# Making the cross term's left factor on GpSimd, and splitting one run of tiles sooner

## The chip, the cores and the metric

The kernel runs on one core of a Trainium2 chip. The metric is the device time of one execution, in microseconds (us). The engines named below are TensorE (PE, the matrix engine; PEld is its weight load), VectorE (DVE), ScalarE (ACT), GpSimd (POOL) and SyncE (SP, which here only issues transfers). Their instruction streams run side by side and meet at semaphores.

## What is computed

```python
def reference(x, adj, L0_gnn_h):            # x, h: 8192 x 128, adj: 8192 x 8192, all float32
    h = maximum(layernorm(x), 0.0)
    return x + (1.0 - 0.1) * (adj @ h) + 0.1 * L0_gnn_h
```

Nearly all the work is the product adj @ h: an 8192 x 8192 matrix times an 8192 x 128 one.

## The kernel before, in words

The output is made in 16 **blocks** of 512 rows. A block sums 64 **tiles** of 128 in the contracted direction. Four tiles of `adj` make a **unit** of 1 MB, which one transfer brings to SBUF (`load_unit`, L218); a ring holds eight units. The matrix `h` is made once, from `x`, in eight **groups** of eight tiles: 512 KB of `x` are transposed on PE (`turn`, L330), VectorE takes the statistics and works out scale and shift (L489 to L540), ScalarE takes the square root (L424) and writes the normalised tiles (L429), which come out in `plain_h` or `early_h`.

A product can be made in two ways. The ten tiles listed in `PLAIN` (0, 4, 8, 15, 25, 32, 36, 46, 50, 57) always use the full float32 product (L347), which shows as two records of the matrix engine. The other 54, listed in `SPLIT`, are handled in **chunks** of three with both factors split into a leading and a trailing part, and three products in a faster format: cross (L354), leading (L364), trailing (L373). The left factors of these are `h1_sb` (ScalarE, L435, a rounded h/4096), `h2_sb` (VectorE `trailing_h`, L545, h - 4096 h1) and `e_sb`, which is 4096 (h - 4097 h1). VectorE makes the difference in `cross_h` (L550) from `h1_sb` and `early_h`, and GpSimd multiplies it by 4096 (`scaled_cross_h`, L277). The right factors of a chunk: ScalarE writes `lead` (PSUM, L465) and `a1_sb` (L470), VectorE writes `d_sb` (L580) and one third of `a2_sb` (L588), and GpSimd the other two thirds of `a2_sb` (L299). In the chunks listed in `POOLED` (5, 8, 11, 14, 17) GpSimd also writes two thirds of `a1_sb` (L288) and one third of `a2_sb` in place of two, and VectorE takes two thirds of `a2_sb`.

In block 0 the left factors aren't there yet. So its first tiles, 0 to `first_tile(FIRST)` - 1, use the full float32 product straight from `unsplit(k)` (`early_products`, L338), and splitting begins with chunk `FIRST`. With `FIRST` = 12 that is tile 43. The matrix engine's order there is written out by hand: groups 0 and 1 turned around the products of unit 0, then turn 2, the four products of unit 1, turn 3, the products of unit 2, and so on to turn 7; then the products of the units that are left; then the chunks.

The other engines' orders are written out too. VectorE's loop (L606) makes for each group g the inverse deviation (with the statistics of group g+1 laid in between), the sums, `trailing_h(g-1)`, the `variance` of group g+1 (L504, L505, L508), and `cross_h(g-1)`. ScalarE may write group 5 to `early_h` only when unit 5 has been used (`EARLY_FREE`). GpSimd takes its eight `scaled_cross_h` in order and after them its part of the chunks. All its work of a chunk therefore stands behind the left factors of group 7. SyncE issues the transfers in one order: the two halves of group 0 of x, unit 0, group 1, unit 1, group 2, and so on.

Of the kernel before, what the change touches and what calls it, by code (L numbers as in the profile page):

```python
# [23 lines left out]
F32 = mybir.dt.float32  # L24
F32R = mybir.dt.float32r
ALU = mybir.AluOpType
# [6 lines left out]
TILES_U = 4  # L33
# [5 lines left out]
PLAIN_AHEAD = (1, 1, 1, 0, 1, 0, 0, 1, 0, 1, 1, 0, 0, 1, 1, 0, 1, 0)  # L39
SPLIT = tuple(k for k in range(64) if k not in PLAIN)  # L40
CHUNKS = len(SPLIT) // WIDE
FIRST = 12
POOLED = (5, 8, 11, 14, 17)
EARLY_AT = (0, 6, 12, 20, 0, 6, 13, 20)
EARLY_FREE = (0, 0, 0, 0, 2, 6, 6, 8)
# [5 lines left out]
HALF = 4096.0  # L51
# [20 lines left out]
def gnn_layer(nc, adj_t, x_t, h_t, out_t):  # L72
# [31 lines left out]
    with ExitStack() as ctx:  # L104
# [3 lines left out]
        def sem(name):  # L108
            return ctx.enter_context(nc.semaphore(name))
# [47 lines left out]
        def group_of(part, g):  # L157

            return part[:, SPLIT_AT[g]:SPLIT_AT[g + 1], :]

        def unsplit_of(g):

            return early_h[:, EARLY_AT[g]:EARLY_AT[g] + SPLIT_AT[g + 1] - SPLIT_AT[g], :]
# [10 lines left out]

        begin_loaded = sem("begin_loaded")
        x_loaded = [sem(f"x_loaded{g}") for g in range(GROUPS)]
        adj_loaded = [sem(f"adj_loaded{j}") for j in range(RING)]
        rows_ready = sem("rows_ready")
        cleared = sem("cleared")
# [8 lines left out]
        scale_ready = sem("scale_ready")  # L188
        h_ready = sem("h_ready")
        h1_ready = sem("h1_ready")  # L190
        e_ready = sem("e_ready")
        h_split = sem("h_split")
        lead_ready = sem("lead_ready")
# [16 lines left out]
        @block.sync  # L210
        def _(sp):
            def load_x(g):
                if g >= X_RING:
                    sp.wait_ge(rows_ready, (g - X_RING + 1) * (TILES_G // BT))
                at = g % X_RING * 2
                sp.dma_start(room[:, at:at + 2, :], x_t[g]).then_inc(x_loaded[g], 16)  # L216

            def load_unit(i, u):  # L218
                at = u % RING * TILES_U
                sp.dma_start(adj_sb[:, at:at + TILES_U, :], adj_t[i, u]).then_inc(adj_loaded[u % RING], 16)  # L220

            def load_base(i, group, half):
                sp.dma_start(base_sb, h_t[i]).then_inc(base_loaded, 16)
                sp.dma_start(xrow_sb, x_t[group, :, half * BM:(half + 1) * BM]).then_inc(base_loaded, 16)

            def wait_for_room(i, u):
                j, v = (i, u - RING) if u >= RING else (i - 1, u + UNITS - RING)
                if isinstance(j, int) and j == 0 and (v + 1) * TILES_U <= PLAIN_FIRST:
                    sp.wait_ge(unit_used, v + 1)
                else:  # L230
                    sp.wait_ge(a2_used, chunk(j, last_chunk(v)) + 1)

            def store(i):
                sp.wait_ge(out_summed, i)
                sp.dma_start(out_t[i - 1], out_sb).then_inc(stored, 16)

            sp.dma_start(room[:, 0, :], x_t[0, :, 0:BM]).then_inc(begin_loaded, 16)  # L237
            sp.dma_start(room[:, 1, :], x_t[0, :, BM:2 * BM]).then_inc(x_loaded[0], 16)  # L238
            for u in range(UNITS):
                if u >= RING:  # L240
                    wait_for_room(0, u)
                load_unit(0, u)
                if u + 1 < GROUPS:
                    load_x(u + 1)
            sp.wait_ge(rows_ready, GROUPS * (TILES_G // BT))
            load_base(0, 0, 0)

            def load_block_unit(i, u, group, half):
                wait_for_room(i, u)
                load_unit(i, u)  # L250
                if u == RING + 4:
                    store(i)
                    load_base(i, group, half)

            for u in range(UNITS):
                load_block_unit(1, u, 0, 1)
            with sp.Fori(1, BLOCKS // 2) as pair:
                for u in range(UNITS):
                    load_block_unit(pair * 2, u, pair, 0)
                for u in range(UNITS):  # L260
                    load_block_unit(pair * 2 + 1, u, pair, 1)
            sp.wait_ge(out_ready, BLOCKS)
            sp.dma_start(out_t[BLOCKS - 1], out_sb).then_inc(stored, 16)
            sp.wait_ge(stored, 16 * (BLOCKS + 1))

        @block.gpsimd
        def _(pool):
            nc.gpsimd.memset(identity[:, :], 0.0).then_inc(cleared, 1)
            pool.wait_ge(cleared, 1)
            nc.gpsimd.affine_select(out=identity[:, :], in_=identity[:, :], compare_op=ALU.not_equal, fill=1.0,  # L270
                                    base=0, pattern=[[-1, P]], channel_multiplier=1).then_inc(identity_ready, 1)

            def scaled_cross_h(g):

                pool.wait_ge(e_ready, g + 1)
                part = group_of(e_sb, g)
                nc.gpsimd.tensor_scalar(part, part.bitcast(F32), HALF, 1.0, ALU.mult, ALU.mult).then_inc(h_split, 1)  # L277

            def landed(i, c):

                u0, u1 = first_tile(c) // TILES_U, (first_tile(c) + 1) // TILES_U
                pool.wait_ge(adj_loaded[u0 % RING], unit_landed(i, u0))
                if u1 > u0:
                    pool.wait_ge(adj_loaded[u1 % RING], unit_landed(i, u1))

            def leading_part(c):

                nc.gpsimd.tensor_scalar(a1_sb[:, c % PARTS, 0:2, :], adj_of(c, 0, 2), BELOW, 1.0,  # L288
                                        ALU.mult, ALU.mult).then_inc(a1_pool, 1)

            def trailing_parts(i, c):

                n, t0 = chunk(i, c), 2 if c in POOLED else 1
                if c + 1 in POOLED:
                    landed(i, c + 1)
                pool.wait_ge(a1_ready, n + 1)
                if reused(i, c):
                    pool.wait_ge(a2_used, n - SLOTS + 1)
                nc.gpsimd.tensor_tensor(a2_sb[:, c % SLOTS, t0:WIDE, :], adj_of(c, t0),  # L299
                                        a1_sb[:, c % PARTS, t0:WIDE, :].bitcast(F32),  # L300
                                        ALU.subtract).then_inc(a2_pool, 1)
                if c + 1 in POOLED:
                    leading_part(c + 1)
                if c == XADD and not (isinstance(i, int) and i == 0):
                    pool.wait_ge(base_loaded, i * 32)
                    pool.wait_ge(out_ready, i)
                    nc.gpsimd.tensor_tensor(out_sb, out_sb, xrow_sb, ALU.add).then_inc(out_summed, 1)  # L307

            for g in range(GROUPS):
                scaled_cross_h(g)  # L310
            if FIRST in POOLED:
                landed(0, FIRST)
                leading_part(FIRST)
            for c in range(FIRST, CHUNKS):
                trailing_parts(0, c)
            with pool.Fori(1, BLOCKS) as i:
                for c in range(CHUNKS):
                    trailing_parts(i, c)

        @block.tensor  # L320
        def _(pe):
# [12 lines left out]
            def early_products(k0, k1):  # L334

                for k in range(k0, k1):
                    pe.wait_ge(h_ready, k + 1)
                    mm = nc.tensor.matmul(large[:, :], unsplit(k), adj_sb[:, k % (RING * TILES_U), :],  # L338
                                          start=(k == 0), stop=False)
                    if k % TILES_U == TILES_U - 1:  # L340
                        mm.then_inc(unit_used, 1)
# [41 lines left out]
            warm(4)  # L383
            turn(0)
            warm(10)
            pe.wait_ge(adj_loaded[0], 16)
            early_products(0, TILES_U // 2)
            turn(1)
            early_products(TILES_U // 2, TILES_U)
# [92 lines left out]
        def _(dve):  # L482
# [59 lines left out]
            def trailing_h(g):  # L542

                dve.wait_ge(h1_ready, g + 1)
                nc.vector.scalar_tensor_tensor(group_of(h2_sb, g), group_of(h1_sb, g).bitcast(F32), -HALF,  # L545
                                               unsplit_of(g), ALU.mult, ALU.add)

            def cross_h(g):

                nc.vector.scalar_tensor_tensor(group_of(e_sb, g), group_of(h1_sb, g).bitcast(F32), -(HALF + 1.0),  # L550
                                               unsplit_of(g), ALU.mult, ALU.add).then_inc(e_ready, 1)

            def add_large(i):
                dve.wait_ge(base_loaded, i * 32)
# [51 lines left out]
            for g in range(1, GROUPS):  # L606
                inverse(g, g + 1)
                if g < GROUPS - 1:
                    sums(g + 2)
                trailing_h(g - 1)  # L610
                if g < GROUPS - 1:
                    variance(g + 2)
                cross_h(g - 1)
            trailing_h(GROUPS - 1)
            cross_h(GROUPS - 1)
            for c in range(FIRST, CHUNKS):
                trailing_parts(0, c)
            with dve.Fori(1, BLOCKS) as i:
# [33 lines left out]
```

## Time and profile before

| | us |
|---|---|
| median of 3 runs | 760.48 |
| lowest and highest | 760.48, 760.71 |
| the profiled execution | 760.67 |
| its span in the trace | 758.9 |

What lies outside the span is 1.8 us. The span falls into a prologue with block 0, until about 68 us, and fifteen blocks of some 46 us each. The page gives busy times by engine over the whole span: PE 99%, DVE 97%, ACT 96%, POOL 90%. A busy share says nothing of which engine sets the pace at a given place; for that one reads the chain that ended last, and then the timelines of the engines around the place in question. In a timeline a row is a start, a duration, an engine and line, and in brackets the time that the engine stood idle before it and what released it. Two instructions following each other on VectorE or ScalarE overlap by some 0.08 us in these records.

### The profile page before, as it was taken

What the parts mean: (1) busy time and instruction counts of PE and PEld (TensorE: products, weight loads), DVE (VectorE), ACT (ScalarE), POOL (GpSimd) and SP (SyncE); (2) the same over time, 40 slices, a digit from 0 to 9 for tenths busy, and PEclk for the clock granted to TensorE, in tenths of its full rate; (3) what the DMA queues carried; (4) which work ended last, traced back from release to release, by engine and by line L of the source; (5) the groups of instructions that cost most, each with busy time, mean ns of one, the idle gap of its engine ahead of it and who ended that gap; (6) DMA issues with size and microseconds to landing.
All of it is one profiled execution on the core that took longest, in us unless ns stands there. A gap on an engine that the chain in (4) does not pass through costs nothing.

```text
span 758.9 us, 11614 instructions
## 1 busy us (share of the span) xinstructions
PE 752.5 (99%) x2968; PEld 552.0 (73%) x2968; DVE 736.0 (97%) x764; ACT 729.5 (96%) x634; POOL 682.8 (90%) x382
## 2 busy tenths in 40 slices
PE   8999999999999999999999999999999999999998
PEld 5547777777777777777777777777777777777776
DVE  5989999999999999999999999999999999999998
ACT  3899999999999999999999999999999999999995
POOL 0149999999999999999999999999999999999996
PEclk9999999999999999999999999999999999999999
DMA  8999999999999999999999999999999999999990
GB/s 355 419 420 421 345 418 354 399 389 361 418 344 423 369 380 400 340 423 354 396 413 348 399 351 422 374 371 407 344 424 355 406 391 353 419 341 409 395 365 25
DMA packets 45225, 285.33 MB, mean 376 GB/s; under 512 B 5152, under 2 KB 5152, under 8 KB 12448
## 3 DMA queue, kind: packets, MB, share of 16 engines
q1 hardware_dynamic: 45072, 285.23, 95.2%
q8 instruction: 3, 0.05, 0.0%
q14 instruction: 6, 0.05, 0.0%
q10 hardware_dynamic: 144, 0.00, 0.0%
HBM read 281.02 MB, written 4.19 MB: 376 GB/s over the span
## 4 chain that ended last, share of the span: by engine, by line
PE 98%; DMA 1%; SPq 0%; DVE 0%; issue 0%; DVEq 0%
PE large L354 25%; PE small L373 25%; PE small L364 25%; PE large L347 17%; PE large L338 4%; DMA room<-x_t 1%; PE lead L330 1%; SPq L220 0%; DVE room L563 0%; SPq L216 0%; SPq L238 0%; SPq L237 0%; DVEq L562 0%
## 5 line engine op out<-in xcount | busy, mean ns | idle before, releaser
L299 POOL TENSOR_TENSOR a_sb<-adj_sb,a_sb 128x1024 fp32r<-128x1024 f32 (+1 forms) x276 | 575.9, 2102 | 20.2 <-PE small L373 12.3
L580 DVE SCALAR_TENSOR_TENSOR d_sb<-lead,adj_sb 128x1536 fp32r<-128x1536 f32 x276 | 483.9, 1753 | 3.7 <-ACT lead L465 3.7
L465 ACT ACTIVATE lead<-adj_sb 128x1536 fp32r<-128x1536 f32 x276 | 396.6, 1437 | 4.6 <-DVE a_sb L588 4.5
L470 ACT ACTIVATE a_sb<-adj_sb 128x1536 fp32r<-128x1536 f32 (+1 forms) x276 | 341.9, 1239 | 0.0
L354 PE MATMUL large<-d_sb,e_sb 128*128 128x512 f32 x828 | 298.0, 468 | 0.0
L373 PE MATMUL small<-a_sb,h_sb 128*128 128x512 f32 x828 | 234.3, 391 | 0.0
L364 PE MATMUL small<-a_sb,h_sb 128*128 128x512 f32 x828 | 234.0, 391 | 0.0
L588 DVE TENSOR_TENSOR a_sb<-adj_sb,lead 128x512 fp32r<-128x512 f32 (+1 forms) x276 | 228.1, 826 | 0.0
L354 PEld LDWEIGHTS large<-d_sb,e_sb 128*128 128x128 f32 x828 | 155.6, 188 | 96.7 <-issue 74.1
L373 PEld LDWEIGHTS small<-a_sb,h_sb 128*128 128x128 f32 x828 | 155.4, 188 | 34.7 <-issue 0.4
L364 PEld LDWEIGHTS small<-a_sb,h_sb 128*128 128x128 f32 x828 | 155.4, 188 | 34.6
L347 PE MATMUL large<-adj_sb,plain_h 128*128 128x512 f32 x306 | 156.1, 591 | 0.0
L288 POOL TENSOR_SCALAR a_sb<-adj_sb 128x1024 fp32r<-128x1024 f32 x77 | 81.1, 1053 | 6.5
L347 PEld LDWEIGHTS large<-adj_sb,plain_h 128*128 128x128 f32 x306 | 57.4, 188 | 12.8 <-issue 0.3
L277 POOL TENSOR_SCALAR e_sb<-e_sb 128x896 fp32r<-128x896 f32 (+2 forms) x8 | 7.3, 911 | 43.4 <-DVE e_sb L550 43.4
L338 PE MATMUL large<-adj_sb,early_h 128*128 128x512 f32 x72 | 32.7, 592 | 0.0
L338 PEld LDWEIGHTS large<-adj_sb,early_h 128*128 128x128 f32 x72 | 13.3, 190 | 14.8 <-issue 12.2
L429 ACT ACTIVATE early_h<-lead,shift,rstd 128x128 f32<-128x128 f32 x54 | 20.8, 466 | 3.1 <-PE large L338 1.6
L489 DVE BATCH_NORM_STATS2 stats<-lead 128x6 f32<-128x128 f32 x64 | 15.3, 283 | 6.5 <-PE lead L330 6.5
L307 POOL TENSOR_TENSOR room<-room 128x512 f32<-128x512 f32 x15 | 19.4, 1296 | 0.0
L563 DVE SCALAR_TENSOR_TENSOR room<-small,room 128x512 f32<-128x512 f32 x16 | 11.1, 691 | 4.0 <-PE small L373 4.0
L556 DVE SCALAR_TENSOR_TENSOR room<-room,large 128x512 f32<-128x512 f32 x15 | 10.3, 687 | 2.1 <-PE large L354 0.5
(31 smaller groups left out, 89.4 us busy)
## 6 DMA issues: line engine op xcount, KB each, us to landing
adj_sb<-adj_t SPq DMA_DIRECT2D x256, 1024.0 KB, 7.2
room<-x_t SPq DMA_DIRECT2D x18, 256.0 KB, 7.4
room<-h_t SPq DMA_DIRECT2D x16, 256.0 KB, 6.4
out_t<-room SPq DMA_DIRECT2D x16, 256.0 KB, 7.1
room<-x_t SPq DMA_DIRECT2D x7, 512.0 KB, 13.4
touch<-adj_t ACTq DMA_DIRECT2D x1, 2.0 KB, 3.2
```

Of the source, the lines that this page charges most:

```text
L288: nc.gpsimd.tensor_scalar(a1_sb[:, c % PARTS, 0:2, :], adj_of(c, 0, 2), BELOW, 1.0, ALU.mult, ALU.mult).then_inc(a1_pool, 1)
L299: nc.gpsimd.tensor_tensor(a2_sb[:, c % SLOTS, t0:WIDE, :], adj_of(c, t0), a1_sb[:, c % PARTS, t0:WIDE, :].bitcast(F32), ALU.subtract).then ...
L338: mm = nc.tensor.matmul(large[:, :], unsplit(k), adj_sb[:, k % (RING * TILES_U), :], start=(k == 0), stop=False)
L347: nc.tensor.matmul(large[:, :], plain_h[:, p, :], adj_sb[:, k % (RING * TILES_U), :], start=(p == 0), stop=False)
L354: mm = nc.tensor.matmul(large[:, :], e_sb[:, c * WIDE + t, :], d_sb[:, c % SLOTS, t, :], start=False, stop=(c == CHUNKS - 1 and t == WIDE ...
L364: mm = nc.tensor.matmul(small[:, :], h1_sb[:, c * WIDE + t, :], a1_sb[:, c % PARTS, t, :], start=(first and t == WIDE - 1), stop=False)
L373: mm = nc.tensor.matmul(small[:, :], h2_sb[:, c * WIDE + t, :], a2_sb[:, c % SLOTS, t, :], start=False, stop=(c == CHUNKS - 1 and t == WID ...
L429: nc.scalar.activation(unsplit(g * TILES_G + k), rows(g, k), ACT.Relu, scale=rstd[:, g % 2, k:k + 1], bias=shift[:, g % 2, k:k + 1]).then_ ...
L465: nc.scalar.activation(lead_of(c), adj_of(c), ACT.Copy, scale=BELOW).then_inc(lead_ready, 1)
L470: nc.scalar.activation(a1_sb[:, c % PARTS, t0:WIDE, :], adj_of(c, t0), ACT.Copy, scale=BELOW).then_inc(a1_ready, 1)
L580: nc.vector.scalar_tensor_tensor(d_sb[:, c % SLOTS, 0:WIDE, :], lead_of(c).bitcast(F32), 1.0 + 1.0 / HALF, adj_of(c), ALU.mult, ALU.subtra ...
L588: nc.vector.tensor_tensor(a2_sb[:, c % SLOTS, 0:t1, :], adj_of(c, 0, t1), lead_of(c, 0, t1).bitcast(F32), ALU.subtract).then_inc(a2_dve, 1)
```

## The change

Three things are changed. `cross_h` is gone from VectorE; `scaled_cross_h` on GpSimd first takes `h2_sb` minus `h1_sb` into `e_sb`, then multiplies it by 4096 as it did. `trailing_h` tells it through a new semaphore, `h2_ready`. `FIRST` is 11, so that splitting begins at chunk 11, tile 40. Unit 0 of block 0 is loaded by four transfers of one tile each with a semaphore for each, and the product of each of the first four tiles waits for its own.

```diff
-FIRST = 12
+FIRST = 11
...
             def load_unit(i, u):
                 at = u % RING * TILES_U
+                if isinstance(i, int) and i == 0 and u == 0:
+                    for t in range(TILES_U - 1):
+                        sp.dma_start(adj_sb[:, t, :], adj_t[0, 0, :, t, :]).then_inc(first_loaded[t], 16)
+                    sp.dma_start(adj_sb[:, TILES_U - 1, :],
+                                 adj_t[0, 0, :, TILES_U - 1, :]).then_inc(adj_loaded[0], 16)
+                    return
...
             def scaled_cross_h(g):
 
+                part = group_of(e_sb, g)
+                pool.wait_ge(h2_ready, g + 1)
+                nc.gpsimd.tensor_tensor(part, group_of(h2_sb, g).bitcast(F32), group_of(h1_sb, g).bitcast(F32),
+                                        ALU.subtract).then_inc(e_ready, 1)
                 pool.wait_ge(e_ready, g + 1)
-                part = group_of(e_sb, g)
                 nc.gpsimd.tensor_scalar(part, part.bitcast(F32), HALF, 1.0, ALU.mult, ALU.mult).then_inc(h_split, 1)
...
                 for k in range(k0, k1):
+                    if k < TILES_U:
+                        pe.wait_ge(first_loaded[k] if k < TILES_U - 1 else adj_loaded[0], 16)
                     pe.wait_ge(h_ready, k + 1)
...
-            pe.wait_ge(adj_loaded[0], 16)
             early_products(0, TILES_U // 2)
...
                 nc.vector.scalar_tensor_tensor(group_of(h2_sb, g), group_of(h1_sb, g).bitcast(F32), -HALF,
-                                               unsplit_of(g), ALU.mult, ALU.add)
-
-            def cross_h(g):
-
-                nc.vector.scalar_tensor_tensor(group_of(e_sb, g), group_of(h1_sb, g).bitcast(F32), -(HALF + 1.0),
-                                               unsplit_of(g), ALU.mult, ALU.add).then_inc(e_ready, 1)
+                                               unsplit_of(g), ALU.mult, ALU.add).then_inc(h2_ready, 1)
...
                 if g < GROUPS - 1:
                     variance(g + 2)
-                cross_h(g - 1)
             trailing_h(GROUPS - 1)
-            cross_h(GROUPS - 1)
```

On GpSimd, at the passage from the left factors to the chunks, the order before is this (`h_sb` stands for `h1_sb` and `h2_sb`, `a_sb` for `a1_sb` and `a2_sb`):

```order
L277 TENSOR_SCALAR e_sb<-e_sb 128x768
L277 TENSOR_SCALAR e_sb<-e_sb 128x896 x3
L299 TENSOR_TENSOR a_sb<-adj_sb,a_sb 128x1024 x2
L288 TENSOR_SCALAR a_sb<-adj_sb 128x1024
L299 TENSOR_TENSOR a_sb<-adj_sb,a_sb 128x512
```

and this after the change, from the left factors of group 6 on:

```order
L285 TENSOR_TENSOR e_sb<-h_sb 128x896
L288 TENSOR_SCALAR e_sb<-e_sb 128x896
L285 TENSOR_TENSOR e_sb<-h_sb 128x896
L288 TENSOR_SCALAR e_sb<-e_sb 128x896
L299 TENSOR_SCALAR a_sb<-adj_sb 128x1024
L310 TENSOR_TENSOR a_sb<-adj_sb,a_sb 128x512
L310 TENSOR_TENSOR a_sb<-adj_sb,a_sb 128x1024 x2
```

Each group has got a two-input instruction ahead of its scaling, and the work of chunk 11 (128x1024 scaled, 128x512 subtracted) stands between the last left factor and the work of chunk 12.

On VectorE, in the loop over the groups, the order before is this, from the left factor of group 1 to that of group 2:

```order
L545 SCALAR_TENSOR_TENSOR h_sb<-h_sb,early_h 128x768
L504 TENSOR_SCALAR within<-spread 128x8
L505 SCALAR_TENSOR_TENSOR gap<-gap 128x8
L508 TENSOR_TENSOR var<-within,gap 128x8
L550 SCALAR_TENSOR_TENSOR e_sb<-h_sb,early_h 128x768
L515 RECIPROCAL rough<-std 128x8
L489 BN_STATS stats<-lead 128x6 x4
L520 TENSOR_TENSOR square<-rough 128x8
```

and after the change:

```order
L557 SCALAR_TENSOR_TENSOR h_sb<-h_sb,early_h 128x768
L516 TENSOR_SCALAR within<-spread 128x8
L517 SCALAR_TENSOR_TENSOR gap<-gap 128x8
L520 TENSOR_TENSOR var<-within,gap 128x8
L527 RECIPROCAL rough<-std 128x8
L501 BN_STATS stats<-lead 128x6 x4
L532 TENSOR_TENSOR square<-rough 128x8
```

The instruction that made `e_sb` is gone; nothing else moved.

## Rows read from the trace of the kernel before

**Rows 1.** The page: busy time by engine; the granted clock in 40 slices.
```profile
PE 752.5 (99%) x2968; PEld 552.0 (73%) x2968; DVE 736.0 (97%) x764; ACT 729.5 (96%) x634; POOL 682.8 (90%) x382
...
PEclk9999999999999999999999999999999999999999
```
**Rows 2.** Chain that ended last, in order of time: start us, us, what.
```profile
3.08 11.32 DMA room<-x_t
14.45 1.09 PE lead L330 x8
15.54 3.44 PE large L338 x8
```
**Rows 3.** Timeline of PE, 30 to 76 us: start us, us, engine line op.
```profile
54.75 0.94 PE L373 MATMUL small<-a_sb,h_sb 128*128 128x512 f32 x3
...
61.40 0.84 PE L354 MATMUL large<-d_sb,e_sb 128*128 128x512 f32 x3
...
63.44 1.02 PE L347 MATMUL large<-adj_sb,plain_h 128*128 128x512 f32 x2
```
**Rows 4.** Timeline of GpSimd, 36 to 66 us.
```profile
51.18 0.94 POOL L277 TENSOR_SCALAR e_sb<-e_sb 128x896 fp32r<-128x896 f32 x1 [3.16 <-DVE e_sb L550]
52.20 4.85 POOL L299 TENSOR_TENSOR a_sb<-adj_sb,a_sb 128x1024 fp32r<-128x1024 f32 x2
```
**Rows 5.** Groups by form: count, then busy us, mean ns, idle before.
```profile
L299 POOL TENSOR_TENSOR a_sb<-adj_sb,a_sb 128x1024 fp32r<-128x1024 f32 x199 | 477.3, 2413 | 14.1 <-PE small L373 12.3
...
L299 POOL TENSOR_TENSOR a_sb<-adj_sb,a_sb 128x512 fp32r<-128x512 f32 x77 | 100.1, 1300 | 6.2
L288 POOL TENSOR_SCALAR a_sb<-adj_sb 128x1024 fp32r<-128x1024 f32 x77 | 81.1, 1053 | 6.5
```
**Rows 6.** Timeline of VectorE, 14 to 50 us, the loop over the groups.
```profile
14.24 0.17 DVE L508 TENSOR_TENSOR var<-within,gap 128x8 f32<-128x8 f32 x1
...
14.68 0.20 DVE L515 RECIPROCAL rough<-std 128x8 f32<-128x8 f32 x1 [0.28 <-ACT std L424]
...
17.42 0.95 DVE L545 SCALAR_TENSOR_TENSOR h_sb<-h_sb,early_h 128x768 fp32r<-128x768 f32 x1
...
19.51 0.20 DVE L515 RECIPROCAL rough<-std 128x8 f32<-128x8 f32 x1
...
20.66 0.15 DVE L525 SCALAR_TENSOR_TENSOR error<-square,var 128x8 f32<-128x8 f32 x1
...
36.24 0.95 DVE L545 SCALAR_TENSOR_TENSOR h_sb<-h_sb,early_h 128x768 fp32r<-128x768 f32 x1
...
37.38 0.17 DVE L508 TENSOR_TENSOR var<-within,gap 128x8 f32<-128x8 f32 x1
...
38.58 0.20 DVE L515 RECIPROCAL rough<-std 128x8 f32<-128x8 f32 x1 [0.16 <-ACT std L424]
...
44.92 1.08 DVE L545 SCALAR_TENSOR_TENSOR h_sb<-h_sb,early_h 128x896 fp32r<-128x896 f32 x1
...
49.00 1.09 DVE L545 SCALAR_TENSOR_TENSOR h_sb<-h_sb,early_h 128x896 fp32r<-128x896 f32 x1 [2.00 <-ACT h_sb L435]
```
**Rows 7.** Timeline of all engines at 43 us (the rows of GpSimd and VectorE).
```profile
43.45 0.94 POOL L277 TENSOR_SCALAR e_sb<-e_sb 128x896 fp32r<-128x896 f32 x1 [4.12 <-DVE e_sb L550]
43.51 0.89 DVE L520 TENSOR_TENSOR square<-rough 128x8 f32<-128x8 f32 x1
```
**Rows 8.** The same at 752 us.
```profile
752.33 1.29 POOL L299 TENSOR_TENSOR a_sb<-adj_sb,a_sb 128x512 fp32r<-128x512 f32 x1
752.37 1.80 DVE L568 SCALAR_TENSOR_TENSOR room<-room 128x512 f32<-128x512 f32 x1
```
**Rows 9.** Timeline of ScalarE, 36 to 66 us: first tile of group 7.
```profile
45.09 0.46 ACT L429 ACTIVATE early_h<-lead,shift,rstd 128x128 f32<-128x128 f32 x1 [0.59 <-DVE shift L537]
```
**Rows 10.** DMA issues from 1.6 us, SyncE's at 1.67: the transfer of unit 0 (count, KB, us to landing).
```profile
adj_sb<-adj_t SPq DMA_DIRECT2D x1, 1024.0 KB, 7.7
```
**Rows 11.** Timeline of PE, 0 to 14.4 us: the first product.
```profile
9.42 1.13 PE L338 MATMUL large<-adj_sb,plain_h 128*128 128x512 f32 x2 [0.93 <-DMA adj_sb<-adj_t]
```

More of the change, by code:

```diff
@@ L176, in gnn_layer @@
         x_loaded = [sem(f"x_loaded{g}") for g in range(GROUPS)]
+        first_loaded = [sem(f"first_loaded{t}") for t in range(TILES_U - 1)]
         adj_loaded = [sem(f"adj_loaded{j}") for j in range(RING)]
@@ L190, in gnn_layer @@
         h1_ready = sem("h1_ready")
+        h2_ready = sem("h2_ready")
         e_ready = sem("e_ready")
```

## The prediction

> **What bounds the kernel now.** I read the page first: the matrix engine is busy 99% of the span, at a granted clock of 9 tenths or more in every slice [rows 1]. Then the chain: it runs through the transfer of group 2 of x until 14.40 us, the eight transposes that waited for it, and from there through matrix work alone [rows 2]. So two things matter. Either the change takes matrix work away, or it makes the matrix engine wait. Every other engine counts only where it makes PE wait, and the one place where the others are nearly late is the passage from full products to chunks. GpSimd scales the last left factor from 51.18 to 52.12 and then makes its part of chunks 12 and 13 in 4.85 us, 2.42 each [rows 4]. Its part of chunk 12 is thus ready at 54.62, and the trailing products of chunk 12 start at 54.75 [rows 3]. That passage has no slack at all on GpSimd. Later it has: a full product in the row takes the matrix engine about 0.9 us more, and GpSimd's 2.4 us per chunk then lie under 2.9.
>
> **Part 1, splitting from tile 40.** Three full products go, at 3.44/4 = 0.86 us each [rows 2], 2.58 in all. One chunk of nine products comes, 63.44 - 61.40 = 2.04 us [rows 3]. Matrix work falls by 0.54 us. But chunk 11 is one of the chunks in which GpSimd scales two thirds of `a1` (1.05 us) and subtracts one third (1.30 us) [rows 5]. In its order both stand behind the last left factor and ahead of chunk 12. With about 0.08 us between instructions that is 2.5 us on an engine without slack, so the 0.54 us saved are only spent waiting: at the trailing products of chunk 12 PE stands where GpSimd puts it. Behind them the rest of the program is the same as before.
>
> **Part 2, the difference on GpSimd, at the passage.** The nearest row is its own two-input instruction: 2.41 us for 1024 elements, 1.30 for 512 [rows 5], a line of 0.19 us and 2.17 ns an element. That gives 1.86 us for 768, 2.13 for 896, 2.41 for 1024. It replaces 1.01 us of VectorE (49.00 + 1.09 = 50.09, and GpSimd starts at 51.18, 0.09 after the difference). A page of the Trainium skill, GPSIMD Engine Reference (section Elementwise, side-by-side cycle accounting), states 4497 ns for 2048 elements; scaled to 896 that is an estimate of 1.97 us, which would take some 1 us off the total in all.
>
> From the end of `h2` of group 7: before, GpSimd ended chunk 12 at 54.62, 4.53 us later. After: 0.09 + 2.13 (difference) + 0.09 + 0.94 (scaling) + 0.08 + 1.05 + 0.08 + 1.30 (chunk 11) + 0.08 + 2.41 (chunk 12) = 8.25 us. The passage costs 3.7 us, whatever happens earlier.
>
> **Part 3, the difference on GpSimd, in the loop over the groups.** At first sight VectorE gains 1 us per group. The rows say otherwise. At 43.45 GpSimd begins a 0.94 us scaling; 0.06 us later VectorE begins a 128x8 multiply of two SBUF operands that takes 0.89 us and ends with GpSimd's instruction [rows 7]; its usual length is 0.15 to 0.17. At 752.37 a VectorE instruction with both inputs in SBUF begins 0.04 us after GpSimd's subtraction and takes 1.80 us: 1.25 until GpSimd has ended at 753.62, then 0.55 of its own [rows 8]. So whichever came second waited for all of the first. The Trainium skill, SBUF (State Buffer), section "Who interferes with whom", has the rule for it: a VectorE instruction with two SBUF inputs contends with a GpSimd instruction that reads SBUF, and issue order decides who blocks. By that rule the removed 1 us comes back as a longer wait wherever GpSimd is first.
>
> Now see what follows `h2` on VectorE. The variance's last instruction, L508, has two SBUF inputs and starts 0.19 us after `h2` ends (36.24 + 0.95 = 37.19, L508 at 37.38 [rows 6]). GpSimd, released by `h2`, starts 0.09 us after it, as in part 2. GpSimd is first. L508 then waits for 1.86 to 2.41 us, and everything behind it too: the square root on ScalarE, the reciprocal, the scale and shift, and so the normalised tiles. From the end of `h2` to the reciprocal L515: after, 0.09 + difference + 0.17 (L508) + 0.27 (ScalarE and back: 14.68 - 14.41, where nothing else delays it) = difference + 0.53. Before it was 19.51 - 18.37 = 1.14 in the first group and 38.58 - 37.19 = 1.39 in the fifth [rows 6]; I take 1.27 for all. Six groups have a variance behind them: three of 768, one of 1024, two of 896, differences 3 x 1.86 + 2.41 + 2 x 2.13 = 12.25. The sum is 12.25 + 6 x 0.53 - 6 x 1.27 = 7.8 us. Off it goes 0.4, because the wait of 0.73 at 43.51 [rows 7] shrinks to some 0.36 (the reciprocal comes later against the scaling). So `h2` of group 7 ends 7.4 us later. From group 6 to group 7 nothing changes: ScalarE, which waits for the shift at 45.09 [rows 9] and shares nothing with GpSimd, sets the 4.08 us from 44.92 to 49.00 [rows 6].
>
> That this delay lands on the path whole follows from the order: chunks can't begin on GpSimd before its last left factor. What slack there was upstream is already inside the gaps that I compare.
>
> **Part 4, unit 0 tile by tile.** The first product starts at 9.42, held by the transfer of unit 0 for 0.93 us [rows 10, 11]. With single tiles it may start up to 1 us sooner. That buys nothing, since turn 2 waits for group 2 of x until 14.40 in any case [rows 2]. Three more issues stand ahead of it on SyncE, and the transfers have smaller rows. From unit 0 at 1.67 to group 2 at 3.08 three issues took 1.4 us [rows 2, 10]; if group 2 lands later by that, everything moves with it; if the smaller transfers make room for it sooner, the gain is below 1.4 us, as PE would be free for turn 2 at about 13.0. The value that I take is 0: the landing was 11.3 us after its issue, so the queue, not the issue, sets it.
>
> **Sum.** 3.7 + 7.4 + 0 = 11.1 us. The profiled execution took 760.67, 0.19 above the median; on the median, 760.48 + 11.1 = 771.6.
>
> **Rivals.**
> *VectorE is first.* If L508 slips in before GpSimd's difference takes effect (GpSimd starts 0.10 us ahead of it, and L505, itself with two SBUF inputs, is then still running), the variance isn't held; what is held is L525, which must wait for difference and scaling. From the end of `h2` to L525 that is 0.18 + 12.25/6 + 0.90 on average, 3.1 us, against 20.66 - 18.37 = 2.29 in the first group [rows 6] and some 0.13 more on average. Six times 0.7, less 0.7 for the wait of rows 7, gives 3.5, and with the passage 7.2: 767.7 us.
> *No blocking, a serial passage.* If the two engines don't hold each other up, `h2` of group 7 comes up to 1.0 us sooner (ScalarE's waits of 0.59 at 45.09 and what is near it [rows 9]), and 3.7 less 0 to 1.0 is left: 763.2 to 764.2. Rows 7 and 8 speak against it.
> *Longer still.* The matrix engine would stand for several us before chunk 11 and again inside it, longer than any wait in the trace. If the clock then falls to 1.2 GHz, a chunk takes 4.1 us in place of 2.04 until it is back, which costs 2 to 4 us more; or group 2 lands 1.4 us later. Together 773 to 776. The Trainium skill, TensorE: Matmul & The Clock Gate (Summary), says that an idle matrix engine loses its full clock; no row here shows a fall.
> *Not slower.* The matrix saving of 0.54 us stands alone: 759.9. For that GpSimd would have to have ended chunk 12 by 54.1, so that its four added pieces (2.13, the 1.05, the 1.30 and the gaps) are gone or the last `h2` comes 4.2 us sooner. It decides at that point, and nothing in the rows gives more than 1.0.
> *The change doesn't do what it says.* The order shows all three edits in place; nothing is left of this.
>
> **Chances.** Forecast, 769.5 to 773: 0.47. VectorE first, 766 to 769.5: 0.24. Serial passage alone, 762.5 to 766: 0.12. Longer still, 773 to 777: 0.12. Not slower: 0.05, of it 0.02 within 0.2%. A range of 764 to 775 holds the first two, about half of the third and most of the fourth: over 8 in 10. A difference of 0.2%, 1.5 us, is about what a measurement of this kernel can tell from none. Faster 0.03, same 0.02, slower 0.95.
>
> **What would show it.** Right: the 128x8 `var` instruction on VectorE with a mean near 2 us in six groups, the reciprocals about 6 us apart, the last `h2` at about 56.4, a wait of the leading products of chunk 11 for GpSimd, trailing products of chunk 12 near 65.8, blocks of 46 us after. If `square` or `error` is the long one, VectorE was first. If none is long and the trailing products of chunk 12 start near 58, it was the passage alone. Wrong would be any change in the length of the later blocks, or a first turn of group 2 away from 14.4.

## The result, and the profile after

| | before | after |
|---|---|---|
| median, us | 760.48 (4 runs, 759.41 to 760.71) | 772.25 (4 runs, 771.36 to 772.75) |
| ratio, with its 95% interval | | 1.0155 (1.0142 to 1.0168) |
| the profiled execution, and its span | 760.67, 758.9 | 771.36, 769.6 |

The changed kernel is 11.8 us slower; 771.6 was forecast. Most of the working holds, but not all of its terms. Two of them were off in opposite directions, and the trace shows which. The profiled execution is the fastest of the four, 10.7 us above the one before; the other 1.1 us between the medians stand in no trace.

First the page of the changed kernel, busy time by engine and the granted clock in 40 slices. The answer to [rows 1] is the 7 in the fourth slice, from 57.7 to 77 us:

```profile
PE 756.0 (98%) x2971; PEld 554.7 (72%) x2971; DVE 742.0 (96%) x758; ACT 732.6 (95%) x636; POOL 700.9 (91%) x392
...
PEclk9997999999999999999999999999999999999999
```

Then the chain that ended last, in order of time (start us, us, what), which stood at [rows 2] as one transfer and after it matrix work alone:

```profile
4.50 9.46 DMA room<-x_t
14.71 0.89 DVE stats L501 x4
17.06 0.87 DVE h_sb L557
18.11 1.75 DVE var L520
22.55 0.87 DVE h_sb L557
23.61 1.74 DVE var L520
...
46.88 2.01 DVE var L520
51.48 2.10 ACT early_h L441 x6
53.61 0.96 ACT h_sb L447
54.59 1.46 DVE h_sb L557
56.12 2.10 POOL e_sb L285
58.30 0.96 POOL e_sb L288
59.33 1.04 POOL a_sb L299
60.45 1.29 POOL a_sb L310
61.88 1.62 PE small L386 x3
```

From 14.7 to 61.9 us the matrix engine isn't in it. The path goes through `h2`, `var`, `h2`, `var`: a multiply-add of 128x768 or more, and then an addition on 128x8 that takes twice as long. The timeline of VectorE has the loop (answers to [rows 6]; start us, us, line, idle before):

```profile
16.98 0.95 DVE L557 SCALAR_TENSOR_TENSOR h_sb<-h_sb,early_h 128x768 fp32r<-128x768 f32 x1
...
18.11 1.74 DVE L520 TENSOR_TENSOR var<-within,gap 128x8 f32<-128x8 f32 x1
20.13 0.20 DVE L527 RECIPROCAL rough<-std 128x8 f32<-128x8 f32 x1 [0.28 <-ACT std L436]
...
22.48 0.95 DVE L557 SCALAR_TENSOR_TENSOR h_sb<-h_sb,early_h 128x768 fp32r<-128x768 f32 x1
...
50.82 1.09 DVE L557 SCALAR_TENSOR_TENSOR h_sb<-h_sb,early_h 128x896 fp32r<-128x896 f32 x1 [0.34 <-ACT h_sb L447]
54.59 1.45 DVE L557 SCALAR_TENSOR_TENSOR h_sb<-h_sb,early_h 128x896 fp32r<-128x896 f32 x1 [2.67 <-ACT h_sb L447]
```

and that of GpSimd what stood beside it, and the passage (answers to [rows 4]):

```profile
18.02 1.81 POOL L285 TENSOR_TENSOR e_sb<-h_sb 128x768 fp32r<-128x768 f32 x1 [16.54 <-DVE h_sb L557]
19.92 0.83 POOL L288 TENSOR_SCALAR e_sb<-e_sb 128x768 fp32r<-128x768 f32 x1
...
54.16 0.94 POOL L288 TENSOR_SCALAR e_sb<-e_sb 128x896 fp32r<-128x896 f32 x1
56.12 2.09 POOL L285 TENSOR_TENSOR e_sb<-h_sb 128x896 fp32r<-128x896 f32 x1 [1.02 <-DVE h_sb L557]
58.30 0.96 POOL L288 TENSOR_SCALAR e_sb<-e_sb 128x896 fp32r<-128x896 f32 x1
```
```profile
61.70 2.38 POOL L310 TENSOR_TENSOR a_sb<-adj_sb,a_sb 128x1024 fp32r<-128x1024 f32 x1
```

GpSimd's difference starts at 18.02 and ends at 19.83. `var` starts at 18.11 and ends at 19.85, with it. It is the picture of [rows 7], six times. The last `h2`, at 54.59, is held as well: the scaling of group 6 ends at 55.10, and `h2` takes 1.45 where it took 1.09.

The matrix engine's passage (answers to [rows 3]):

```profile
57.85 1.62 PE L367 MATMUL large<-d_sb,e_sb 128*128 128x512 f32 x3 [4.46 <-DVE d_sb L587]
59.27 0.63 PE L377 MATMUL small<-a_sb,h_sb 128*128 128x512 f32 x1
60.43 1.22 PE L377 MATMUL small<-a_sb,h_sb 128*128 128x512 f32 x2 [0.53 <-POOL a_sb L299]
61.88 1.62 PE L386 MATMUL small<-a_sb,h_sb 128*128 128x512 f32 x3 [0.23 <-POOL a_sb L310]
63.30 1.49 PE L367 MATMUL large<-d_sb,e_sb 128*128 128x512 f32 x3
64.58 1.37 PE L377 MATMUL small<-a_sb,h_sb 128*128 128x512 f32 x3
65.79 0.85 PE L386 MATMUL small<-a_sb,h_sb 128*128 128x512 f32 x3
```

Here is the term that I had only as a rival. Three products took 0.84 before [rows 3]; here they take 1.62, and start 1.28 apart. The view by stretches has the clock (us, then busy time of PE, PEld, DVE, ACT, POOL; PEclk; DMA share; GB/s):

```profile
50.00:55.00 5.00, 3.39 (x8) 1.14 (x6) 1.92 (x5) 4.97 (x11) 2.91 (x2) 1.00 1.01 410
55.00:60.00 5.00, 2.05 (x4) 1.16 (x4) 5.00 (x4) 5.00 (x5) 3.81 (x4) 0.54 1.01 413
60.00:65.00 5.00, 4.34 (x9) 3.01 (x10) 3.56 (x5) 4.50 (x5) 4.92 (x4) 0.50 0.08 31
65.00:70.00 5.00, 5.00 (x20) 3.64 (x18) 4.56 (x4) 4.27 (x4) 4.05 (x4) 0.93 0.46 143
```

The engine had stood idle since 53.39; the granted clock is 0.54 of full in the next stretch and 0.50, which is 1.2 GHz, in the one after.

**The account in the trace.** The trailing products of chunk 12 started at 54.75 and now start at 65.79, 11.04 us later. That splits into

- the first `h2`: 16.98 for 17.42 [rows 6], -0.44 (an earlier landing of group 2 of x);
- from the first `h2` to the last: 54.59 - 16.98 = 37.61 for 31.58, +6.03;
- the last `h2` itself, 1.45 for 1.09, +0.36;
- from its end (56.04) to GpSimd's part of chunk 12 (61.70 + 2.38 = 64.08): 8.04 for 4.53, +3.51;
- from there to the products: 65.79 - 64.08 = 1.71 for 0.13, +1.58.

The spans differ by 10.7, 0.3 less; the 0.3 is given back within the first blocks. VectorE's first instruction on the finished sum of block 1 (L556, L563 after the change) comes at 113.25 before and at 124.00 after, 10.75 apart, and from there a block takes 45.8 us in both traces.

### The profile page after: what moved, and what is told of

It reads as the page before. It is cut to its first block, busy times and chain, and to the rows that moved or that the text cites. A ratio compares the mean times of both kernels' runs of the same rounds, so it can differ in the third digit from the quotient of the medians.

```text
span 769.6 us, 11636 instructions
## 1 busy us (share of the span) xinstructions
PE 756.0 (98%) x2971; PEld 554.7 (72%) x2971; DVE 742.0 (96%) x758; ACT 732.6 (95%) x636; POOL 700.9 (91%) x392
## 4 chain that ended last, share of the span: by engine, by line
PE 92%; DVE 4%; DMA 1%; ACT 1%; POOL 1%; SPq 0%; issue 0%; DVEq 0%
PE large L367 25%; PE small L386 25%; PE small L377 25%; PE large L360 17%; DVE var L520 1%; DMA room<-x_t 1%; DVE stats L501 1%; DVE h_sb L557 1%; ACT early_h L441 0%; POOL e_sb L285 0%; ACT h_sb L447 0%; ACT std L436 0%; POOL a_sb L310 0%; SPq L224 0%; POOL a_sb L299 0%
## 5 line engine op out<-in xcount | busy, mean ns | idle before, releaser
L285 POOL TENSOR_TENSOR e_sb<-h_sb 128x896 fp32r<-128x896 f32 (+2 forms) x8 | 16.1, 2010 | 33.7 <-DVE h_sb L557 33.7
L351 PE MATMUL large<-adj_sb,early_h 128*128 128x512 f32 x66 | 30.1, 592 | 0.0
L436 ACT ACTIVATE std<-var 128x8 f32<-128x8 f32 (+1 forms) x9 | 1.9, 208 | 14.2 <-DVE var L520 14.2
```

## The experiments

Times are medians; each ratio is to the kernel before on the same chip, with its 95% interval.

**One edit at a time.** Three kernels: the kernel before with the difference on GpSimd alone, with `FIRST = 11` alone, and with the tile-by-tile load alone; the diffs are the three parts of the change.

> The kernel before with one of the three edits: GpSimd makes the difference. Splitting begins at tile 43 as before, unit 0 comes in one transfer. Theory (VectorE waits for GpSimd's difference in the loop): the 128x8 var instruction takes 1.7 to 2.3 us six times, the last h2 ends some 6 us later than before (near 56.4 us), the difference itself adds 1.1 us at the passage, so 7.3 us more, and 1 to 2 us on top where the clock falls in the wait: 768 to 770. Rival (the cost sits in the serial passage alone): about 761.6, with var instructions of 0.17 us.

> The kernel before with FIRST = 11 alone. Theory (GpSimd has no slack at the passage): its part of chunk 11, 1.05 + 1.30 us and the gaps, stands ahead of chunk 12, the trailing products of chunk 12 start 2.4 us later, 762.9. Rival (the matrix engine sets the end): 0.5 us less work, 760.0.

> The kernel before with unit 0 loaded tile by tile alone. In the changed kernel group 2 of x landed at 13.96 us in place of 14.40. Theory (the prologue hangs on that landing): everything up to the passage moves by 0.4 us and the total with it, 760.1. Rival (the landing is scatter): 760.5.

| | us | ratio | against before |
|---|---|---|---|
| difference on GpSimd | 769.14 | 1.0120 (1.0103 to 1.0137) | +8.7 |
| splitting from tile 40 | 763.34 | 1.0046 (1.0029 to 1.0063) | +2.9 |
| unit 0 by tiles | 760.83 | 1.0009 (0.9999 to 1.0018) | +0.4 |

Each edit of the first two costs by itself, and so neither of their rivals stands. The sum is 12.0 for a change that cost 11.8, but that they add up so well is in part chance, since each of the two pays for a lower clock of its own. With `FIRST = 11` alone the matrix engine stands for 2.13 us ahead of chunk 11, and the granted clock falls:

```profile
50.00:55.00 5.00, 3.62 (x9) 2.92 (x10) 5.00 (x5) 4.60 (x4) 4.84 (x4) 0.67 1.02 413
```

Its trailing products of chunk 12 start 1.04 us after GpSimd's part of it, for 0.13 before; that more than covers the 0.5 us by which the cost exceeds the 2.4 expected. With the difference alone the clock is 0.50 from 60 to 65 us, and from the trailing products of chunk 12 to those of chunk 13 it takes 4.93 us (61.12 to 66.05) for 3.02 (54.75 to 57.77): 1.9 us. The changed kernel pays 1.58 once. In the first kernel the `var` instructions of 768 elements' groups are again 1.73 to 1.74 us, and from first `h2` to last there are 53.87 - 16.22 = 37.65 us, as in the changed kernel. The third edit gained nothing; its expectation, 0.4 us of gain, failed. More on it below.

**Who blocks whom: the variance first.** The changed kernel with one more wait on GpSimd:

```diff
                 pool.wait_ge(h2_ready, g + 1)
+                pool.wait_ge(var_ready, min(g + 4, GROUPS + 1))
                 nc.gpsimd.tensor_tensor(part, group_of(h2_sb, g).bitcast(F32), group_of(h1_sb, g).bitcast(F32),
```

> The changed kernel, but GpSimd's difference also waits for the variance that follows h2 on VectorE, so that the var instruction is ahead of it. Theory (whichever of the two is second waits for the whole of the first): var takes 0.17 us again, and the wait moves to the square or error instruction, which now stand behind the difference and the scaling; about 2.4 us of the 6 in the loop come back, 769 to 770. Rival (var is long for another reason, as that it is made of late operands): var stays long. Second rival (GpSimd slows VectorE only at this one instruction): all of the loop's delay comes back, about 765.5.

Measured: 771.02 us, 1.0149 (1.0132 to 1.0166). VectorE's timeline of the first group:

```profile
18.38 0.17 DVE L521 TENSOR_TENSOR var<-within,gap 128x8 f32<-128x8 f32 x1
19.12 0.20 DVE L528 RECIPROCAL rough<-std 128x8 f32<-128x8 f32 x1 [0.57 <-ACT std L437]
20.08 0.46 DVE L533 TENSOR_TENSOR square<-rough 128x8 f32<-128x8 f32 x1
20.67 0.78 DVE L538 SCALAR_TENSOR_TENSOR error<-square,var 128x8 f32<-128x8 f32 x1
```

and GpSimd's beside it:

```profile
18.70 1.82 POOL L286 TENSOR_TENSOR e_sb<-h_sb 128x768 fp32r<-128x768 f32 x1 [17.21 <-DVE var L521]
20.60 0.83 POOL L289 TENSOR_SCALAR e_sb<-e_sb 128x768 fp32r<-128x768 f32 x1
```

`var` is short again; `square` ends at 20.54 with the difference (20.52), and `error` at 21.45 with the scaling (21.43). The wait went to where the theory puts it; both rivals fall. But the loop shortened only by 0.9 us (53.96 - 17.24 = 36.72 for 37.61) where 2.4 was expected. Two waits, for difference and scaling, took the place of one. In the terms of the prediction this is nearly the rival "VectorE is first", made on purpose. What is held is as described, but the time is some 3 us above the rival's (771.0 for 767.7). The clock has about half of that. The other half lies in the loop, 5.14 us longer than before where the rival had 3.5: GpSimd, which here waits for `var`, starts 0.51 us after the end of `h2` (18.70 for 18.19), where the rival counted 0.18.

**Taking the second SBUF operand away.** The changed kernel, with work tiles in PSUM:

```diff
-        mean2 = sb("mean2", [P, TILES_G])
-        within = sb("within", [P, TILES_G])
-        square = sb("square", [P, TILES_G])
+        mean2, within, square, rough2 = (small[:, P + n * TILES_G:P + (n + 1) * TILES_G] for n in range(4))
...
+                nc.vector.reciprocal(rough2[:, k0:k1], std[:, k0:k1])
                 nc.vector.reciprocal(rough[:, k0:k1], std[:, k0:k1]).then_inc(ln_step, 1)
...
```

> The changed kernel, with four of the small work tiles (mean2, within, square and a second copy of the reciprocal) in PSUM, so that var, square, error, rstd and shift each have at most one input in SBUF; the warm-up products write to another bank for that. GpSimd does what it did. Theory (VectorE waits for GpSimd only where both inputs are in SBUF): no var or square above 0.2 us, the last h2 ends near 49.5 us, the passage of 3.5 us is what is left, 763.5. Rival (any VectorE instruction is held up beside GpSimd's difference): the waits stay, 771 to 772.

Measured: 765.49 us, 1.0070 (1.0054 to 1.0085). VectorE in the first group, then one wait that is left, and the last `h2`:

```profile
18.25 0.17 DVE L518 TENSOR_TENSOR var<-small,gap 128x8 f32<-128x8 f32 x1
...
19.97 0.16 DVE L531 TENSOR_TENSOR small<-rough,small 128x8 f32<-128x8 f32 x1
...
29.78 0.75 DVE L507 TENSOR_TENSOR gap<-stats 128x8 f32<-128x8 f32 x1
...
48.06 1.09 DVE L556 SCALAR_TENSOR_TENSOR h_sb<-h_sb,early_h 128x896 fp32r<-128x896 f32 x1 [2.16 <-ACT h_sb L445]
```

and GpSimd beside that wait, and before and after the last `h2`:

```profile
29.47 1.04 POOL L286 TENSOR_SCALAR e_sb<-e_sb 128x1024 fp32r<-128x1024 f32 x1
...
48.16 1.79 POOL L286 TENSOR_SCALAR e_sb<-e_sb 128x896 fp32r<-128x896 f32 x1
50.03 2.11 POOL L283 TENSOR_TENSOR e_sb<-h_sb 128x896 fp32r<-128x896 f32 x1
```

No `var` or `square` waits, though GpSimd does just what it did. The loop takes 48.06 - 17.11 = 30.95 us, 6.7 less than in the changed kernel, 0.6 less than before. The same trace holds the comparison that this needs: `gap` (L507) still has both inputs in SBUF, and at 29.78 it takes 0.75 us for 0.17 and ends at 30.53, with GpSimd's scaling (29.47 + 1.04 = 30.51). That settles the cause: it isn't that GpSimd is busy, but that both inputs come from SBUF. The size was missed by 2.0 us, and the second fence says where 0.8 of it is: the block works in the other direction too. GpSimd's scaling at 48.16 takes 1.79 in place of 0.94, since VectorE's `h2` of 48.06 to 49.15, with two SBUF inputs, was ahead of it, and the last difference starts 0.8 us later for it. The rest is the clock, which falls here as well (0.50 from 55 to 60 us): the trailing products of chunk 12 start at 59.78, 1.79 us after GpSimd's part (57.99) for 0.13 before. Against these two, the last `h2` ended 0.35 sooner than expected (49.15 for 49.5).

**The clock.** Two kernels. In the first, fifteen more warm-up products stand between the last early product and chunk 11.

> The changed kernel, with fifteen more 128-column warm-up products on the matrix engine between the last early product and chunk 11, about 4.3 us of them, where it stood idle for 4.5 us. Theory (the fall of the clock after the wait costs 1.6 us on the path): the granted clock stays at full through 55 to 65 us, trailing products of chunk 12 start near 64.2, 1.6 us less than the changed kernel, 770.6. Rival (GpSimd sets the end, the slow products are hidden under its 2.4 us a chunk): no change, 772.2.

Measured: 771.73 us, 1.0149 (1.0133 to 1.0164), 0.5 less than the changed kernel with overlapping scatter (770.37 to 772.07). Its stretches:

```profile
55.00:60.00 5.00, 3.16 (x22) 2.48 (x21) 5.00 (x4) 5.00 (x5) 3.81 (x4) 1.00 0.98 401
60.00:65.00 5.00, 3.58 (x10) 2.60 (x11) 4.02 (x5) 4.95 (x5) 4.92 (x4) 0.77 0.08 34
```

The fifteen products took 3.51 us, not 4.3, and 1.12 us stayed empty behind them. The clock held until 62 us and then fell (0.85 from 62 to 63 us, 0.50 from there), behind the waits of 1.41 and 0.73 us inside chunk 11. The experiment moved the fall and didn't prevent it, so it decided nothing. The second kernel fills those waits too, with products of a zero tile that add nothing:

```diff
...
+            pe.wait_ge(zeros_ready, 1)
+            add_nothing(19)
             for c in range(FIRST, CHUNKS):
...
+                    if first and isinstance(i, int) and i == 0 and t == 1:
+                        add_nothing(6)
...
                 leading_products(0, c, c == FIRST)
+                if c == FIRST:
+                    add_nothing(4)
```

> The changed kernel, with products of a zero tile (they add nothing to the sum) in all three waits of the passage: nineteen before chunk 11, six before its leading products that wait for GpSimd, four before its trailing products. GpSimd also clears that tile once, 0.2 us ahead of group 6. Theory (the slow clock costs 1.2 to 1.6 us behind GpSimd's pace at chunk 12): the granted clock stays near 1.00 from 50 to 70 us and the total falls to 770.8 (770.5 to 771.1). Rival (GpSimd alone sets the end): clock near 1.00, total still 772.2 or, by the clearing, 772.4.

Measured: 770.76 us, 1.0133 (1.0117 to 1.0148), 1.5 less than the changed kernel; none of its four runs (770.35 to 771.24) reaches the fastest of that one's (771.36).

```profile
55.00:60.00 5.00, 4.76 (x39) 4.42 (x38) 4.30 (x4) 5.00 (x5) 3.80 (x4) 1.00 1.04 424
60.00:65.00 5.00, 4.91 (x32) 4.22 (x30) 4.82 (x5) 5.00 (x6) 4.84 (x4) 1.00 0.18 74
```
```profile
65.38 0.94 PE L393 MATMUL small<-a_sb,h_sb 128*128 128x512 f32 x3
```

In its timeline the trailing products of chunk 12 start at 65.38, 9.68 us after the last `h2` starts (55.70); in the changed kernel it was 65.79 - 54.59 = 11.20. GpSimd's pace is the same in both: its part of chunk 12 is ready 9.53 us after that start (61.57 + 3.66 = 65.23) for 9.49. So the difference, 1.5 us, is the 1.58 of the account above. The clock's part is shown.

**The landing.** The kernel before, with the load by tiles and the work tiles in PSUM:

> The kernel before (VectorE makes the difference, splitting from tile 43), with the small work tiles in PSUM as above and unit 0 loaded tile by tile. Theory: the 0.73 us that the square instruction waited for GpSimd at 43.5 us is gone and group 2 of x lands 0.4 us sooner, so the last h2 ends up to 1.1 us sooner; the matrix engine is then the bound at the passage, and 0.1 (wait of chunk 12) plus 0.4 (its own earlier start) is all that can come out: 760.0 to 759.9. Rival (the waits there were on the path in full): 759.3.

Measured: 760.19 us, 0.9999 (0.9990 to 1.0008). No difference. But the traces side by side show something about the load. The transposes of group 2 start at 14.45 us in the trace before, at 13.02 and 12.92 in the two other traces with unit 0 in one transfer, and at 14.01, 14.21, 14.27, 14.15, 14.25, 15.06 and 15.08 in the seven with tiles. So the 0.44 us of the account can't be put down to the tiles; they may rather keep the early landing from happening. Three traces against seven show a tendency, no more. It led to another edit, on the kernel before:

```diff
                 load_unit(0, u)
-                if u + 1 < GROUPS:
-                    load_x(u + 1)
+                if u == 0:
+                    load_x(1)
+                    load_x(2)
+                elif 2 <= u < GROUPS - 1:
+                    load_x(u + 1)
```

> The kernel before, with the transfer of group 2 of x issued ahead of unit 1; unit 0 in one transfer. In the traces so far the transposes of group 2 start at 12.9 to 13.0 us where the transfer has landed by then, and at 14.0 to 15.1 where it hasn't. Theory (the whole prologue hangs on that landing): they start at 13.0 in every run, the later parts follow unless unit 1 is then late (it lands by about 14.4), total 759.3 to 759.6 with little scatter. Rival (the landing doesn't reach the end of the program): 760.5.

> The same, with the small work tiles of VectorE in PSUM. Theory: another 0.1 to 0.2 us at the passage, since VectorE no longer waits there for GpSimd's scaling while the matrix engine does wait 0.1 us for GpSimd: 759.2 to 759.5. Rival (no effect): as the kernel with the order alone.

Measured: 759.73 us, 0.9989 (0.9980 to 0.9998), and with PSUM 759.63, 0.9987 (0.9978 to 0.9996). The turn of group 2 starts at 13.33 in the first (row below) and at 13.51 in the second, where 13.0 was expected, with no wait for a transfer. In the first the trailing products of chunk 12 start at 53.70, 1.05 us sooner than before, and the span is 1.1 us shorter: the landing reaches the end of the program. Both times lie 0.13 us over the upper end of what was expected, and the scatter isn't small (759.14 to 760.24 in the first). These are the only versions that beat both kernels, by 0.8 and 0.9 us of 760. PSUM adds nothing that can be told from scatter.

```profile
13.33 1.04 PE L333 MATMUL lead<-identity,room 128*128 128x128 f32 x8
```

## Why the prediction was right or wrong

- **What bounds.** Right. The passage has no slack on GpSimd, and the 0.54 us of matrix work saved never showed: `FIRST = 11` alone cost 2.9 us.
- **Part 1 and 2, the passage, 3.7 us.** Measured 3.51 in the trace. The difference took 2.09 us for 896 elements, 2.13 was taken from the line through GpSimd's rows (the estimate from the figure in the Trainium skill, GPSIMD Engine Reference, Elementwise, side-by-side cycle accounting, was 1.97; the trace lies nearer to the rows). The leading products of chunk 11 waited for GpSimd, as said.
- **Part 3, the loop, 7.4 us.** The mechanism is right at the place named: `var`, behind GpSimd, six times. The size is off by 1.0: 6.03, with the last `h2`'s own 0.36 6.39. Step at fault: "difference + 0.53" from the end of `h2` to the reciprocal. It added the full 0.17 of the instruction behind GpSimd's end; `var` ended with it, within 0.02 us, as `square` in [rows 7] had already shown (43.51 + 0.89 = 44.40, and GpSimd's 43.45 + 0.94 = 44.39). Measured are 2.20 us for 2.39 in the first group, 0.15 of it from this and 0.05 from the difference itself (1.81 for 1.86): six times 0.2. The 0.4 taken off for the wait at 43.51 came to 0.25. "From group 6 to group 7 nothing changes" was wrong too: 3.77 for 4.08 us, as ScalarE found the shift ready. And the last `h2` at 56.4 was wrong by those and by the 0.44 of the landing: 54.59. That `h2` itself would be held by the scaling of group 6 wasn't in the sum.
- **Part 4, the load, 0.** Right in sum: 760.83 for 760.46, and the interval of the ratio includes 1. The wait of turn 2 stayed. A first turn of group 2 away from 14.4 was named as a sign of being wrong, and it came (14.01); but it moves by more than that between traces of kernels with the old load (14.45, 13.02, 12.92), so it told nothing.
- **The clock.** The sum had 0 for it; it was a rival with a share of 0.12, at 2 to 4 us. It fell, and it cost 1.5 to 1.6. Here the sum was wrong, and it came out near the measured time by luck: the loop was 1.0 too dear, and the 1.1 us by which the medians lie further apart than the two traces is in no term. The trace shows the engine idle from 53.39 to 57.85, and a granted clock of 0.54 from 55 to 60 us and 0.50 from 60 to 65. This agrees with the Trainium skill, TensorE: Matmul & The Clock Gate (Why this matters for your kernels), by which an idle gap between products takes the full clock away.
- **The rivals.** "VectorE is first" didn't happen in the changed kernel; made on purpose, with GpSimd starting later than the rival had it, it cost 10.6 us, not 7.2. "A serial passage alone", 763.2 to 764.2, is refuted by the six `var` rows. The block is shown from three sides: order (the first goes), operands (one input in PSUM, no wait) and direction (GpSimd waits too). All three agree with the rule in the Trainium skill, SBUF — State Buffer, section "Who interferes with whom".

## What to carry to other kernels

Before work is moved from VectorE to GpSimd, look at what VectorE does next: an instruction of 0.17 us with two SBUF inputs behind a 1.8 us GpSimd instruction costs 1.8 us, and if it heads a chain through other engines all of it is on the path. An operand in PSUM takes the wait away. And where a change makes the matrix engine stand, put the lower clock into the sum, not only into the range: it cost 1.6 us behind a wait of 4.46, and 0.9 behind one of 2.13. Look also at which transfer the first busy stretch hangs on, since its place in the queue was worth more here than any of the three edits.

## What the runs showed that was not expected

A short two-input instruction that was blocked ends together with the one that blocked it (19.85 and 19.83; 20.54 and 20.52; 44.40 and 44.39), so its own 0.15 us are covered. A long one has the same 0.15 covered and no more: the last `h2` ran 0.94 us past the end of the scaling at 55.10, for 1.09 alone. GpSimd is held in the same way: a 0.94 us scaling ran 0.80 past the end of `h2` and took 1.79 in all. The clock fell even with 3.5 of the 4.5 us filled, behind gaps of 1.4 and 0.7 us inside chunk 11, and stayed full only when all three waits were filled. And in three kernels that load alike, group 2 of x landed at 14.40 us in one, and in the two others early enough for its transposes to start at 13.02 and 12.92.
